# A GRU and ternary feed-forward kernel on eight cores: x products as single matmuls, weight pieces of 1024 columns, another order around W_hh's bound

### Which function is being tuned?

```python
def cell(h, x):
    gi = x @ W_ih + b_ih
    gh = h @ W_hh + b_hh
    i_r, i_z, i_n = jnp.split(gi, 3, axis=-1)
    h_r, h_z, h_n = jnp.split(gh, 3, axis=-1)
    r = jax.nn.sigmoid(i_r + h_r)
    z = jax.nn.sigmoid(i_z + h_z)
    n = jnp.tanh(i_n + r * h_n)
    h_new = (1.0 - z) * n + z * h
    return (h_new, h_new)
...
def _ternary_quant(w):
    s = jnp.mean(jnp.abs(w))
    wq = jnp.round(jnp.tanh(w / (s + EPS))) * jnp.arctanh(s)
...
def _linear_bit(x, w, g):
    xq = _act_quant(_rmsnorm(x, g))
    return jnp.einsum('bsd,od->bso', xq, _ternary_quant(w))
...
    swish = jax.nn.silu(_linear_bit(x, w1, g1))
    x_v = _linear_bit(x, w2, g2)
    return _linear_bit(swish * x_v, w3, g3)      # added to x
```

### What was edited?

The eight x products of the main loop are no longer two halves per step: their 128 matmuls are dealt out one by one over steps 3 to 13 (14 in each of steps 3 to 8, but 8 in step 7; 10 in each of 9 to 13), all behind `put_gates`. The products for places 6 and 7 are ordered otherwise around the row maximum. VectorE takes W_hh's bound ahead of the new share of step 2, makes the scales and casts ahead of the next change, and copies places 4 to 7 after it; the scaled identity `by_c` is made on GpSimd. Weight pieces have 1024 columns, one or two per step; rounding takes the pieces of the step before; averages come in steps 9, 26 and 43 instead of 11, 27 and 43; the first token maximum moves one step ahead. (The one hunk left out declares the semaphore `by_done`.)

```diff
--- before.py
+++ after.py
@@ -73,7 +73,7 @@
     NOC = H // OW
     EPS = 1e-8
     RAW = HC * D
-    PIECE = 512
+    PIECE = 1024
     PIECES = RAW // PIECE
     LOADS = 4
     SPLITS = 3 * KC
@@ -247,9 +247,9 @@
         def tile(j):
             return slice(j * CHUNKS, (j + 1) * CHUNKS)
 
-
-        X_JOBS = [(BLIND + i // 2, i % 2) for i in range(2 * (STEPS - AHEAD))]
         X_MATMULS = KC * KC
+
+        X_SHARES = {t: 8 if place(t) == STEPS - 1 else 14 if t <= BASE else 10 for t in range(BLIND, STEPS - 2)}
 
         def x_home(i):
 
@@ -260,20 +260,17 @@
 
             return i if i > TOGETHER + 2 else (1 if i > TOGETHER + 1 else 0)
 
-        def x_part(t, late_part):
-
-            if (t, late_part) in X_JOBS:
-                n = X_JOBS.index((t, late_part))
-                return AHEAD + n // 2, n % 2
-            return None
+        def x_share(t):
+
+            done = sum(n for s, n in X_SHARES.items() if s < t)
+            return range(done, min(done + X_SHARES.get(t, 0), X_MATMULS * (STEPS - AHEAD)))
 
         def x_ready(t):
 
-            return [AHEAD + n // 2 for n in range(1, len(X_JOBS), 2) if X_JOBS[n][0] == t]
-
-        READY = (5, 19, 35)
-        MEAN = (11, 27, 43)
-        AT_ONCE = 2
+            return [AHEAD + m // X_MATMULS for m in x_share(t) if m % X_MATMULS == X_MATMULS - 1]
+
+        READY = (5, 18, 35)
+        MEAN = (9, 26, 43)
         LOG = MEAN[-1] + 1
         NEWTON = 3
 
@@ -284,10 +281,10 @@
 
         def abs_pieces(t):
 
-            return pieces(READY, t, (AT_ONCE + 1, AT_ONCE, AT_ONCE))
+            return pieces(READY, t, (2, 1, 1))
 
         def tanh_pieces(t):
-            return pieces([t0 + 1 for t0 in MEAN], t, (AT_ONCE,) * 3)
+            return pieces([t0 + 1 for t0 in MEAN], t, (1, 1, 1))
 
         TOK_BANK, GAIN_BANK, XQ_BANK, HIDDEN_BANK, DOWN_BANK = (7, 1), ((0, 3), (2, 3)), (0, 0), (2, 3), (0, 1)
         LAST_N = NBLK * NOC - 1
@@ -459,6 +456,9 @@
                     pool.wait_ge(base_kept, main_count.stored(t + 1 - STEPS))
                     less_base(t, place(t + 1) == 0, place(t + 1))
                 whole_state(t)
+                if t == BLIND - 1:
+                    pool.wait_ge(scales_done, 1)
+                    pool.tensor_tensor(by_c[:, :], identf[:, :], C.broadcast_to([P, P]), ALU.mult).then_inc(by_done, 1)
                 if BASE <= t + 1 < LAST:
                     keep_base(t + 1)
                 if LOG <= t < LOG + 2:
@@ -516,15 +516,13 @@
                 return pe.matmul(x_home(i)[tile(j), P:], xT[:, k, tile(place(i))], wih[:, k, j, :], start=(k == 0),
                                  stop=(k == KC - 1), skip_group_check=True)
 
-            def x_matmuls(i, part):
-
-                if part != 1:
+            def x_matmuls(i, these):
+
+                if these[0] == 0:
                     at_least(pe, x_sb, x_before(i))
-                half = X_MATMULS // 2
-                these = {None: range(X_MATMULS), 0: range(half), 1: range(half, X_MATMULS)}[part]
                 for m in these:
                     last = x_matmul(i, m // KC, m % KC)
-                if part != 0:
+                if these[-1] == X_MATMULS - 1:
                     last.then_inc(x_ps, 1)
 
             def put_gates(t, c):
@@ -670,14 +668,13 @@
                     pe.wait_ge(small_in, 96)
                     pe.matmul(shift_bank[:, :], b_to_in, b_in, start=True, stop=True, skip_group_check=True)\
                         .then_inc(bias_ps, 1)
-            x_matmuls(TOGETHER, None)
-            x_matmuls(TOGETHER + 1, 0)
+            x_matmuls(TOGETHER, range(X_MATMULS))
+            x_matmuls(TOGETHER + 1, range(X_MATMULS))
             to_row(rowm[:, KC:KC + 1], max_done, 2)
-            x_matmuls(TOGETHER + 1, 1)
+            x_matmuls(TOGETHER + 2, range(KC))
             everywhere(P + 1, 2)
-            for i in range(TOGETHER + 2, AHEAD):
-                x_matmuls(i, None)
-            pe.wait_ge(scales_done, 3)
+            x_matmuls(TOGETHER + 2, range(KC, X_MATMULS))
+            pe.wait_ge(by_done, 1)
             pe.wait_ge(hn_sb, 1)
             for t in range(BLIND - 1, MAIN):
                 s, mode = place(t), kind(t)
@@ -698,8 +695,6 @@
                         pe.wait_ge(split_done, SPLITS)
                     products(t - 1, change_hi[:, (t - 1) % RING, :], whh_lo, False)
                     products(t - 1, change_hi[:, (t - 1) % RING, :], whh_lo, True).then_inc(rest_ps, 1)
-                if (job := x_part(t, 0)) is not None:
-                    x_matmuls(*job)
                 if LAST + 1 < t < MAIN - 1:
 
                     fill(sum_bank[slot(t + 1)], 2)
@@ -710,12 +705,12 @@
                     if t == LAST + 1:
                         pe.wait_ge(const_done, 2)
                         pe.wait_ge(wq_done, PIECES)
+                for m in x_share(t):
+                    x_matmuls(AHEAD + m // X_MATMULS, [m % X_MATMULS])
                 if s == STEPS - 1:
                     if t + 1 == MAIN:
                         pe.wait_ge(ffn.ss_done, 1)
                     shift(t + 1)
-                if (job := x_part(t, 1)) is not None:
-                    x_matmuls(*job)
                 if t == TOKENS:
 
                     pe.wait_ge(hist_done, BLK_STEPS)
@@ -882,7 +877,7 @@
                     for k, j in ((0, slice(0, KC)), (1, slice(0, KC // 2))):
                         act.activation(whh_hi[:, k, j, :], whh_raw[:, k, j, :], ACT.Identity, scale=W_SCALE)\
                             .then_inc(whh_hi_done, 1)
-                    act.wait_ge(scales_done, 3)
+                    act.wait_ge(scales_done, 2)
                 step(t, kind(t), main_count)
                 if BASE < t and stored(kind(t - 1)):
                     act.wait_ge(rest_ps, main_count.stored(t - 1))
@@ -894,8 +889,9 @@
                                        scale=gcols[:, KC * i + c:KC * i + c + 1]).then_inc(diag_done, 1)
                 for i, m in abs_pieces(t):
                     act.wait_ge(raw_in[m * LOADS // PIECES], 16 * i + 16)
-                    at_least(act, abs_chain, PIECES * i + m - 1)
-                    act.activation(scr[:, m % 2, :], raw[:, piece(m)], ACT.Abs, accum_out=asum[:, i, m:m + 1])\
+                    at_least(act, abs_chain, PIECES * i + m)
+                    act.activation(scr[:, :, :], raw[:, piece(m)].rearrange("p (i n) -> p i n", i=2), ACT.Abs,
+                                   accum_out=asum[:, i, m:m + 1])\
                         .then_inc(abs_chain, 1)
                 if LOG + 2 <= t < LOG + 2 * (NEWTON + 1) and (t - LOG) % 2 == 0:
                     act.wait_ge(root_done, (t - LOG) // 2)
@@ -1042,7 +1038,8 @@
                                          op1=ALU.subtract).then_inc(split_done, 1)
 
             def weights_work(t):
-                for i, m in tanh_pieces(t):
+
+                for i, m in tanh_pieces(t - 1):
                     dve.wait_ge(wtanh_done, PIECES * i + m + 1)
                     if i == 0 and m == 0:
 
@@ -1242,13 +1239,12 @@
                 link(dve.tensor_scalar(W_SCALE.bitcast(I32), exps[:, 0:1], -1.0, float((254 + 14) << 23), ALU.mult,
                                        ALU.add))
                 dve.tensor_tensor(C, W_SCALE, H_SCALE, ALU.mult).then_inc(scales_done, 1)
+                dve.wait_ge(scales_done, 1)
+                dve.tensor_scalar(INV_C.bitcast(I32), C.bitcast(I32), -1.0, float(254 << 23), ALU.mult, ALU.add)\
+                    .then_inc(scales_done, 1)
                 for k, j in ((1, slice(KC // 2, KC)), (2, slice(0, KC)), (3, slice(0, KC))):
                     dve.tensor_scalar(whh_hi[:, k, j, :], whh_raw[:, k, j, :], W_SCALE, None, ALU.mult)\
                         .then_inc(whh_hi_done, 1)
-                dve.wait_ge(scales_done, 1)
-                dve.tensor_scalar(by_c[:, :], identf[:, :], C, None, ALU.mult).then_inc(scales_done, 1)
-                dve.tensor_scalar(INV_C.bitcast(I32), C.bitcast(I32), -1.0, float(254 << 23), ALU.mult, ALU.add)\
-                    .then_inc(scales_done, 1)
 
             for t in range(MAIN):
                 s, mode = place(t), kind(t)
@@ -1258,21 +1254,19 @@
                     take_x(BLIND)
                     weight_bound()
                 candidate(t, mode, main_count)
-                share_of_new(t, main_count.stored(min(t - 1, LAST - 1)) if t + 1 < MAIN else 0)
                 if t == BLIND - 1:
                     dve.wait_ge(max_ps, 3)
                     one_of_row()
-                    take_x(BLIND + 1)
-                    take_x(BLIND + 2)
+                share_of_new(t, main_count.stored(min(t - 1, LAST - 1)) if t + 1 < MAIN else 0)
+                if t == BLIND - 1:
+                    weight_scales()
                 if BLIND <= t + 1 < MAIN:
                     next_input(t + 1)
-                if t == BLIND - 1:
-                    weight_scales()
                 if s == STEPS - 1 and t + 1 < MAIN:
```

(9 more changed lines are left out.)

### What does the profiler show before the change?

How to read it: one execution, slowest core, us unless ns; L and a number is a source line. 1 busy time by engine, 2 the same in 40 slices (tenths; PEclk the granted TensorE clock), 3 DMA queues, 4 the chain that set the end, 5 groups by cost and what they waited for, 6 DMA issues and landing times.

```text
span 274.3 us, 10479 instructions; the slowest of 8 cores (270.4 to 274.3 us)
## 1 busy us (share of the span) xinstructions
PE 198.6 (72%) x4396; PEld 119.8 (44%) x4396; DVE 170.4 (62%) x507; ACT 183.0 (67%) x484; POOL 106.9 (39%) x235
## 2 busy tenths in 40 slices
PE   0799889998976665466766665657778858798691
PEld 0243344544554554354554554444335533643340
DVE  0032687868467775455677776565677685578981
ACT  2006846677668878688688899886787755675940
POOL 0030202224333332245555555444677664236500
PEclk9998899999999999999999999999999995999997
DMA  6999992000000443400004446000000000000011
GB/s 164 270 334 355 334 331 90 2 2 2 6 2 2 158 166 145 155 5 2 2 5 158 156 155 215 22 2 2 5 2 2 1 2 2 0 1 2 0 38 47
DMA packets 6499, 22.96 MB, mean 84 GB/s; under 512 B 672, under 2 KB 1064, under 8 KB 5296
## 3 DMA queue, kind: packets, MB, share of 16 engines
q1 hardware_dynamic: 5840, 22.02, 24.0%
q10 hardware_dynamic: 608, 0.22, 0.4%
HBM read 21.72 MB, written 0.52 MB: 81 GB/s over the span
## 4 chain that ended last, share of the span: by engine, by line
PE 28%; ACT 26%; DVE 25%; issue 7%; DMA 7%; SPq 2%; POOL 2%; DVEq 1%; POOLq 0%; ACTq 0%
PE bank L551 12%; DMA stage<-w_hh 7%; ACT keep_new L777 6%; PE bank L516 5%; DVE share_new L980 5%; ACT opened L771 5%; ACT inner L779 5%; DVE change_hi L998 5%; DVE change_flat L994 4%; ACT opened L774 4%; PE bank L543 3%; PE bank L632 3%; PE bank L614 3%; DVE whh_lo L1041 2%; ACT whh_hi L866 1%
## 5 line engine op out<-in xcount | busy, mean ns | idle before, releaser
L551 PE MATMUL bank<-whh_hi,change_hi 128*32 128x128 f16 (+1 forms) x1696 | 45.8, 249 | 47.6 <-DVE change_hi L998 46.2
L551 PEld LDWEIGHTS bank<-whh_hi,change_hi 128*32 128x32 f16 x1696 | 36.2, 97 | 63.1 <-DVE change_hi L998 57.6
L516 PE MATMUL bank<-stage 128*32 128x384 f32 x512 | 48.8, 516 | 8.4 <-DMA stage<-w_ih 8.4
L349 POOL TENSOR_TENSOR share_old<-opened,hcur 128x128 f32<-128x128 f32 x52 | 24.7, 476 | 71.3 <-ACT opened L774 71.0
L543 PE MATMUL bank<-gates,by_c 128*32 128x128 f32 (+1 forms) x848 | 46.1, 334 | 3.8 <-issue 2.5
L364 POOL TENSOR_TENSOR hcur<-share_new,share_old 128x128 f32<-128x128 f32 x56 | 30.8, 550 | 34.4 <-DVE share_new L980 34.4
L771 ACT ACTIVATE opened<-bank,sc 128x128 f32<-128x128 f32 x53 | 19.4, 367 | 36.2 <-PE bank L551 36.1
L980 DVE TENSOR_TENSOR share_new<-inner,keep_new 128x128 f32<-128x128 f32 x56 | 18.8, 337 | 27.2 <-ACT inner L779 27.2
L543 PEld LDWEIGHTS bank<-gates,by_c 128*32 128x32 f32 x848 | 23.8, 111 | 23.9 <-issue 12.7
L905 ACT ACTIVATE raw<-raw,at 128x512 f32<-128x512 f32 x48 | 31.7, 708 | 0.0
L968 DVE SCALAR_TENSOR_TENSOR bank<-bank,sc,opened 128x128 f32<-128x128 f32 x53 | 18.9, 356 | 20.2 <-ACT opened L771 19.0
(11 more groups left out here) (150 smaller groups left out, 284.2 us busy)
## 6 DMA issues: line engine op xcount, KB each, us to landing
raw<-w SPq DMA_DIRECT2D x12, 1024.0 KB, 6.4
stage<-w_ih SPq DMA_DIRECT2D x4, 768.0 KB, 12.2
stage<-w_hh SPq DMA_DIRECT2D x3, 768.0 KB, 18.6
stage<-x_t SPq DMA_DIRECT2D x4, 256.0 KB, 9.6
gains<-g SPq DMA_DIRECT2D x1, 1024.0 KB, 31.3
stage<-w_hh SPq DMA_DIRECT2D x2, 384.0 KB, 21.4
stage<-x_res SPq DMA_DIRECT2D x1, 512.0 KB, 6.5
out<-room_a SPq DMA_DIRECT2D x2, 256.0 KB, 2.1
```

The lines of the kernel that those rows point to most:

```text
L516: return pe.matmul(x_home(i)[tile(j), P:], xT[:, k, tile(place(i))], wih[:, k, j, :], start=(k == 0), stop=(k == KC - 1), skip_group_check ...
L551: last = pe.matmul(to[slot(t)][tile(j), 0:cols.stop - cols.start], state[:, tile(k)], w[:, k, j, cols], start=False, stop=False, skip_grou ...
```

### What were the times without the change?

| | |
|---|---|
| time, median of 3 runs | 277.35 us (275.55 to 277.95) |
| the profiled execution's own time | 276.1 us |
| its span, slowest core | 274.3 us (all cores 270.4 to 274.3) |
| busy: PE, DVE, ACT, POOL | 198.6 (72%), 170.4 (62%), 183.0 (67%), 106.9 us (39%) |
| chain that ended last, by engine | PE 28%, ACT 26%, DVE 25%, issue 7%, DMA 7% |
| x product matmul L516, x512 | 516 ns mean, 48.8 us busy |
| candidate, change and transposition on DVE | L968 356, L971 292, L980 337, L994 about 300, L998 312 ns each |
| tanh of the candidate, ACT L779 | 309 ns |
| weight pieces: ACT L898, ACT L905, DVE L1053, each x48 | 616, 708, 418 ns |

### Faster or slower?

Run time went up by 2.2%.

The change made the kernel slower. The median of four runs is 283.67 us (279.68 to 284.07) against 277.15 us (275.55 to 277.95) before; the ratio is 1.0215 with a 95% interval of 1.0153 to 1.0277, +6.5 us on the medians. The profiled execution took 283.84 us. In some executions the cores of a die run at a granted clock of about 0.88 and lose some per cent whatever the kernel; the ratios leave these out (and the run of 284.07 us, over 1.5% above the fastest), and the text compares undisturbed executions, or the fastest core, at a clock of 0.98 or more.

What follows compares the result with a forecast made beforehand. In steps 3 to 11 it took the kernel as held not by the recurrence alone, with VectorE in the chain. Terms of -4.3, +0.6, -0.3 and -0.5 sum to -4.5 us: 272.9 us, range 269.8 to 276.3.

Steps and rivals of the forecast that it cites:

- the order of the x work: Main loop, steps 3 to 11: VectorE's copy waits for a product mostly ended early; 35.3 us against 39.6, -4.3.
- The bound by VectorE: Steps 4 to 7: VectorE's copy, split and candidate-to-change path bound each step at 4.2 us, step 7 0.5 more.
- Steps 12 and 13: End of the x work in the main loop: these two steps now carry x work, +0.6 us.
- The start: Around W_hh's bound: casts freed of two copies bring step 3 1.2 us forward, four copies precede its candidate; net -0.3.
- The pieces: Weight work: pieces of 1024 columns, rounded one step later, take a wait for tanh off VectorE, -0.5 us.
- The rival: w2's loads shift two steps against TensorE's instructions; three more issue gaps of 2.51 us would give 281 us; slower chance 0.07.

### Why was the prediction wrong?

The forecast was 272.9 us, 4.5 us faster, with a chance of 0.07 for more than 1% slower; measured were 283.67 us, 6.5 us slower. The main cause: in six steps TensorE stood still, 7.0 us in all, until VectorE had copied an x product out of the one bank that the next product needed.

**Main cause.** The step that failed is the order of the x work: it said that VectorE's copy waits for a product that mostly ends early in its step's share, and so that steps 4 to 7 would take 4.2 us, bound by VectorE, and steps 3 to 11 35.3 us together, 4.3 less than the 39.6 before. They took 43.4 us (38.65 to 82.04 on the slowest core, from the first products of step 3 to those of step 12). It looked at who waits for the product and not at who waits for the copy. A share that ends one product and begins the next needs the only x bank emptied in between, and the copy comes last in VectorE's step. Six steps do this (4, 5, 6, 9, 10, 12), and TensorE waited 7.0 us in them; the changes of steps 6 to 8 then came 5.7 us apart for 3.9 to 4.5 before, and from change 4 to change 16 the way grew by 6.4 us. With the same matmuls dealt 16 to a step, so that no share crosses, the wait vanished and the fastest core took 267.5 us for 274.9. With a second bank for two products and the shares unchanged, three waits and 5.1 us went, and the other three stayed. With the shares alone on the kernel before, the fastest core went from 270.4 to 276.7 us. The Trainium skill says it as a rule, in Perfetto Trace Analysis, section Matmuls: independent groups of matmuls should rotate through different banks of PSUM, so that the emptying of one overlaps the next. The trace agrees, with 2.10 us for one group that did not.

**The bound by VectorE came out near in sum.** The forecast put steps 4 to 7 at 4.2 us each, 0.5 more for step 7, and step 8 at 3.6, 20.9 us in all. With the second bank, the changed kernel took 20.4 us from change 4 to 9 (4.40, 3.84, 3.84, 4.28, 4.04), and the kernel before 22.5. Single steps are off by up to 0.4 us either way, and that they cancel in the sum is luck. The gain that the prediction saw was there to be had in these steps, but with these shares it needs two banks. In steps 9 to 13 even this kernel keeps three crossings and loses its lead again.

**Steps 12 and 13 were put at +0.6 us.** From change 12 to 16 it is 16.65 us for 13.29, +3.4: 0.5 of it stands behind step 11's ten matmuls (3.82 us), step 12 crosses (5.07 us), and in step 13 VectorE must wait for the last of ten matmuls before its copy and so starts the next candidate late (4.44 us).

**The start was put at -0.3 us net, and came out near it.** From W_hh's bound to the transposition of step 4 it is 10.27 us before and 9.23 after, -1.0: the four copies, 1.9 us, do stand ahead of the candidate of step 3, but the casts are that much earlier. Part of the copies' cost falls a step later than forecast, as TensorE's next work waits for them (0.4 us in the changed kernel, 0.9 with the x products as halves). Between two kernels that differ in the start and have the halves and the larger pieces, it is 15.30 us from the bound to change 5 with the old start and 14.90 with the new one, -0.4.

**The pieces were put at -0.5 us.** Alone, they took the fastest core to 268.1 us from 268.8 to 270.4 before, and steps 16 to 55 to 135.9 us from 137.2, with 0.3 us lost between change 4 and 16 (49.87 us for 49.57): right in sign, about twice the size on a core without gaps.

**The rival in part.** The prediction named issue gaps of TensorE beside weight loads as the way to the other side, in w2's loads. There they went (at most 0.4 us); in w3's loads they came, 6.9 us on the slowest core, and followed by a granted clock of 0.66 on average over 10 us. On the fastest core they play no part. They are the larger part of why the time lost more than the fastest core did: the slowest core stood 3.3 us further above the fastest than before, 2.0 of it in steps 16 to 55, where the gaps are, and 1.3 already at change 4, as the two cores got through W_hh's bound 1.9 us apart (30.99 and 32.89 us). The changed kernel's execution of 279.68 us, with only 3.2 us between its cores, shows the loss with little of this: 2.5 us over before's median. Whether the larger pieces made the gaps larger or chance did stays open: with larger pieces five profiles have 6.1 to 8.5 us of gaps on some core, with the old ones three have 3.2 to 5.3, and 16 of 40 cores against 1 of 24 lost 4.0 us or more in w3's loads. That the 281 us given for this rival lie near the measured time is chance: most of the loss came from the copies.

### What carries over to other kernels?

When work is cut finer and dealt over an in-order engine, look at every border between two accumulations in one buffer: if the border falls inside one engine's share, that engine waits for the other to empty the buffer, and the other may do so only at the end of its own step. Either let shares end at the borders or give the next accumulation another bank. And read a profile of several cores by its fastest core as well as its slowest: the first shows what a change does to every core, the second adds what disturbs only some.

### What did the runs show of the hardware?

The issue gaps line up with the fetches of TensorE's own instructions. A queue of kind "instruction" moves packets of 16 KB (36 of them, 0.59 MB, which is 67 bytes for each of TensorE's 8,776 matmuls and weight loads; that they are TensorE's is inferred from this and from the times below). On the slowest changed core they start at 154.06, 160.14, 167.41 and 175.20 us; the four gaps end at 156.74, 162.40, 169.69 and 177.53, 2.3 to 2.7 us after. Each of the four starts within 0.6 us of the end of a 1 MB load (154.07, 160.69, 167.41 and 175.28 us, by the load's last packet). The view of the transfers for 160.1 to 160.3 us:

```profile
q8 instruction: 1, 0.02, 30.1%
q1 hardware_dynamic: 10, 0.01, 14.5%
```

In before the three gaps of w2's loads end at 101.63, 108.37 and 115.67 us, 2.3 to 2.4 us after packets at 99.19, 105.97 and 113.33, with loads that end at 99.27, 105.97 and 113.71 us (the last one but for a single packet). It looks as if a fetch waits behind the load; no run tested it. Such packets start at the end of loads on the fastest changed core too (150.41, 156.90 and 163.36 us, loads to 150.47, 157.08 and 163.67), and no gap there is over 0.4 us: the coincidence alone does not make one. The loads of w3 are also longer on the slowest changed core, 4.0 to 5.6 us in packets of 2,048 bytes, than w2's on before's profiled core (3.3 to 3.5 us, 8,192 bytes), and the longest gap in them is 3.30 us for 2.51. The Trainium skill, in Runtime: NRT & Kernel Launch, section Terms, describes an instruction memory for each engine, refilled in blocks of 16 KiB; the packets here have that size, 16,384 bytes.
